# Bias rows of the experts on 128 rows, batch 1's choice of experts from the ordinary router, and K casts on ScalarE

### What is the reference?

```python
# third sublayer: attention, 32 query heads, 8 key/value heads of 16 features, RoPE, causal
qkv = x @ w_qkv.T + b_qkv
q, k = apply_rope(q), apply_rope(k)
attn = softmax(where(causal, q @ k.T / sqrt(16), -1e20))
x = layernorm(x + (attn @ v) @ w_o.T + b_o)
# fourth sublayer: mixture of 3 experts, 2 used
ratio = mean(|x[:, 153:]|) / (mean(|x[:, :153]|) + 1e-8)      # per batch
scores = softmax(concat([x, ratio]) @ gate_w + gate_b)        # per token
top_val, top_idx = top_k(scores, 2); top_val /= sum(top_val) + 1e-8
for i in range(2):
    j = top_idx[:, 0, i]            # the first token of a batch chooses the experts of all its tokens
    out += top_val[..., i] * (act_j(x @ w1[j] + b1[j]) @ w2[j] + b2[j])
# act_0 = tanh, act_1 = gelu, act_2 = silu
```

### What does the change do?

In the third sublayer the zeroing on POOL goes Qs and Ks first, then Vs, then Kop, each with its own signal. The casts of K into Kop for the first three tiles are done by ScalarE, and the layer norm apply of the earlier residual is put into exponential step 31. In the fourth, the bias operand has 128 rows (rows 0 and 32 filled, the rest zero) against 128 rows of ones; batch 1's choice comes from row 0 of its ordinary router, whose gate and logits products stand at steps 5 and 6 instead of 13 and 15; and the adding of an expert's output goes ahead of that step's weight splits.

```diff
--- before.py
+++ after.py
@@ -113,15 +113,16 @@
 
-XT1_AT, XT1_LO_AT = 5, 5
-GATE_AT, LGT_AT, LOGITS_AT, EXP_AT = (0, 13), (0, 13), (1, 15), (4, 16)
-RATIO_AT, FIRST_EXP_AT, RANK_AT, TOP_AT, BIAS_AT = 4, 4, 7, (9, 17), 16
-BIAS_LOAD_AT = 13
+XT1_AT, RATIO_AT, STRENGTH_AT = 2, 5, 1
+GATE_AT, LGT_AT, LOGITS_AT, EXP_AT = (0, 5), (0, 5), (2, 6), 6
+RANK_AT, SELECT_AT, TOP_AT, BIAS_AT = 7, 8, (9, 10), 17
+BIAS_LOAD_AT = 15
+SPLIT_AT = 9
 
 def split_up_to(j):
 
-    return min(j + AHEAD + 1, NM if j > RANK_AT else STEP["pre", 2, 0])
+    return min(j + AHEAD + 1, NM if j > SPLIT_AT else STEP["pre", 2, 0])
 
 def max_unit(p, u):
@@ -135,6 +136,9 @@
 
 MAXSEQ = [(p, u) for p in range(PAIRS) for u in range(2 if p < EARLY else 3)]
 NMAX = len(MAXSEQ)
+
+INIT = (1, 4)
+INIT_K = 3
 ALONE = 16
 NEXP = 6 * NKV
 GP = PAIRS // 4
@@ -180,6 +184,7 @@
 
 OUT_AT = 3
+LN_AT = 31
 R_STRENGTH, R_RATIO, R_EXP, R_RANK = 33, 39, 42, 45
@@ -316,18 +321,19 @@
         sel, m_end = region(m_end, [(f"sel{i}", [P, E], F32) for i in range(B)])
         nsel, m_end = region(m_end, [(f"nsel{i}", [P, E], F32) for i in range(B)])
         bsel, m_end = region(m_end, [(f"bsel{i}", [P, 4, FE], F32) for i in range(B)])
-        g, m_end = region(m_end, [(f"g{i}", [P, T, E], F32) for i in range(18)])
-        wt = [g[16], g[17]]
+        gs, m_end = region(m_end, [(f"g{i}", [P, T, E], F32) for i in range(2 * 17)])
+        gs = [gs[0:17], gs[17:34]]
+        wt = [gs[0][16], gs[1][16]]
         wslot, m_end = region(m_end, [(f"wslot{i}", [P, T], F32) for i in range(2 * B)])
         (mvl, sdl, rsl), m_end = region(m_end, [("mvl", [P, T, 2], F32), ("sdl", [P, T], F32), ("rsl", [P, T], F32)])
-        (b2r,), m_end = region(m_end, [("b2r", [BR + 1, 2, H], F32)])
+        (b2r,), m_end = region(m_end, [("b2r", [P, 2, H], F32)])
         assert m_end <= pf_end
         ex, m_end = region(pf_end + 2 * HT * H * 4, [(f"ex{i}", [P, S], F32) for i in range(FE)])
         ea, m_end = region(m_end, [(f"ea{i}", [P, S], F32) for i in range(FE)])
         eb, m_end = region(m_end, [(f"eb{i}", [P, S], F32) for i in range(3)])
         eah, m_end = region(m_end, [(f"eah{i}", [P, S], F32R) for i in range(FE)])
         eal, m_end = region(m_end, [(f"eal{i}", [P, S], F32R) for i in range(FE)])
-        b2p, m_end = region(m_end, [(f"b2p{i}", [BR + 1, 2, H], F32R) for i in range(B)])
+        b2p, m_end = region(m_end, [(f"b2p{i}", [P, 2, H], F32R) for i in range(B)])
         assert m_end <= a_end - 2 * HT * S * 4
         ps = ctx.enter_context(nc.psum_tensor("ps", [P, 8, 512], F32))
@@ -549,9 +555,7 @@
             for b in range(B):
                 if b == 0:
                     pool.wait_ge(s_fdn, NI * B)
-                    nc.gpsimd.memset(f32(Kop[:]), 0.0)
-                    nc.gpsimd.memset(Vs[:, :, :, HD:VW], 1.0).then_inc(s_init, 1)
-                if b:
+                else:
                     pool.wait_ge(s_o, NKV * b)
                     pool.wait_ge(s_on, 4 * b)
                 for q in Qs:
@@ -560,6 +564,9 @@
                     nc.gpsimd.memset(f32(k[:, :, 3 * HD + 2:HR]), 0.0)
                     last = nc.gpsimd.memset(f32(k[:, :, 3 * HD:3 * HD + 2]), -1.0)
                 last.then_inc(s_init, 1)
+                if b == 0:
+                    nc.gpsimd.memset(Vs[:, :, :, HD:VW], 1.0).then_inc(s_init, 1)
+                    nc.gpsimd.memset(f32(Kop[:]), 0.0).then_inc(s_init, 1)
                 for t in range(T):
                     bt = b * T + t
@@ -697,7 +704,7 @@
                 n += 2
                 if b == 0:
                     tp_hi(("A1", 0))
-                act.wait_ge(s_init, b + 2)
+                act.wait_ge(s_init, INIT[b])
 
                 def q_operands(t):
                     for k in range(4):
@@ -706,11 +713,22 @@
                         evac(Qop[:, 4 * k:4 * k + 4, t * P:(t + 1) * P],
                              ps[:, ob + u % 4, :].rearrange("p (a q) -> p a q", a=4), s_eq)
+                def k_operands(t):
+                    u = 5 * (b * T + t) + 4
+                    act.wait_ge(s_init, INIT_K)
+                    act.wait_ge(s_tq, u + 1)
+                    src = ps[:, ob + u % 4, :].rearrange("p (a q) -> p a q", a=4)
+                    for s in range(2):
+                        last = nc.scalar.activation(Kop[HR * s:HR * s + HR, s::2, t * P:(t + 1) * P],
+                                                    src[HR * s:HR * s + HR], ACT.Identity)
+                    last.then_inc(s_ek, 1)
+
                 ob = A1O
                 for t in range(T):
                     bt = b * T + t
                     if t:
                         q_operands(t - 1)
+                        k_operands(t - 1)
                     if t == 1:
                         ln_std(("F0", 1) if b == 0 else ("A1", 0))
                     act.wait_ge(s_rot, bt + 1)
@@ -829,11 +847,10 @@
                 if j in LGT_AT:
                     act.wait_ge(s_lgT, LGT_AT.index(j) + 1)
                     evac(lgT[:], ps[:, AUX, :], s_lgTe)
-                if j in EXP_AT:
-                    act.wait_ge(s_sh, EXP_AT.index(j) + 1)
-                    nc.scalar.activation(g[1][:], g[0][:], ACT.Exp).then_inc(s_ex, 1)
-                if j == FIRST_EXP_AT:
-                    first_exp(1)
+                if j == EXP_AT:
+                    for b in range(B):
+                        act.wait_ge(s_sh, b + 1)
+                        nc.scalar.activation(gs[b][1][:], gs[b][0][:], ACT.Exp).then_inc(s_ex, 1)
                 if j == XT1_AT:
                     tp_hi(("M", 1))
                 if j == BIAS_AT:
@@ -946,18 +963,23 @@
                 nc.vector.scalar_tensor_tensor(base0[:, 0, :], gb[:, 0, :], rat[:, 0:1], gb[:, 1, :], ALU.mult,
                                                ALU.add).then_inc(s_ratr, 1)
                 dve.wait_ge(s_ratr, b + 1)
+
+            def first_shifted():
+
                 step(tt(rt0[0:1, 3:6], rt0[0:1, 0:3], base0[0:1, 0, :], ALU.add))
                 step(nc.vector.reduce_max(rt0[0:1, 6:7], rt0[0:1, 3:6], AX.X))
                 nc.vector.tensor_scalar(rt0[0:1, 8:11], rt0[0:1, 3:6], rt0[0:1, 6:7], None,
                                         ALU.subtract).then_inc(s_z0, 1)
-            def ranks(b):
-
-                dve.wait_ge(s_e0, b + 1)
+            def first_probs():
+
+                dve.wait_ge(s_e0, 1)
                 step(nc.vector.reduce_sum(rt0[0:1, 15:16], rt0[0:1, 12:15], AX.X))
                 step(nc.vector.reciprocal(rt0[0:1, 16:17], rt0[0:1, 15:16]))
                 step(nc.vector.tensor_scalar(rt0[0:1, 20:23], rt0[0:1, 12:15], rt0[0:1, 16:17], None, ALU.mult))
-                a, c, d = (rt0[0:1, k:k + 1] for k in (20, 21, 22))
+
+            def ranks(a, c, d):
+
                 lt = [rt0[0:1, k:k + 1] for k in (24, 25, 26)]
                 ge = [rt0[0:1, k:k + 1] for k in (28, 29, 30)]
                 tt(lt[0], a, c, ALU.is_lt)
@@ -990,18 +1012,24 @@
             def router_logits(b):
                 dve.wait_ge(s_lg, b + 1)
+                g = gs[b]
                 logits = ps[:, AUX, :].rearrange("p (t e) -> p t e", t=T)[:, :, 0:E]
                 step(tt(g[2][:], logits, base0[:].to_broadcast([P, T, E]), ALU.add))
                 nc.vector.reduce_max(g[3][:, :, 0:1], g[2][:], AX.X).then_inc(s_lgr, 1)
                 dve.wait_ge(s_lgr, b + 1)
                 tt(g[0][:], g[2][:], bc(col(g[3], 0)), ALU.subtract).then_inc(s_sh, 1)
-            def top_two(b):
-
+            def probabilities(b):
+
+                g = gs[b]
                 dve.wait_ge(s_ex, b + 1)
                 step(nc.vector.reduce_sum(g[3][:, :, 1:2], g[1][:], AX.X))
                 step(nc.vector.reciprocal(g[3][:, :, 2:3], g[3][:, :, 1:2]))
                 step(tt(g[4][:], g[1][:], bc(col(g[3], 2)), ALU.mult))
+
+            def top_two(b):
+
+                g = gs[b]
                 a, c, d = (col(g[4], k) for k in range(3))
                 tt(col(g[6], 0), a, c, ALU.max)
                 step(tt(col(g[6], 1), a, c, ALU.min))
@@ -1015,7 +1043,7 @@
 
             def expert_weights(b):
-                w = wt[b]
+                w, g = wt[b], gs[b]
                 tt(g[14][:], rank0[b][:, None, :].to_broadcast([P, T, E]), bc(col(g[11], 0)), ALU.mult)
                 step(tt(g[15][:], rank1[b][:, None, :].to_broadcast([P, T, E]), bc(col(g[11], 1)), ALU.mult))
                 step(tt(w[:], g[14][:], g[15][:], ALU.add))
@@ -1122,11 +1150,12 @@
                     dve.wait_ge(s_xb, b)
                     add_y(last_key, 0, last_x, 4 * Y["A1", b - 1])
                 dve.wait_ge(s_a1d, 64)
-                dve.wait_ge(s_init, b + 2)
+                dve.wait_ge(s_init, INIT[b])
                 pb, ob = A1P, A1O
                 def k_operands(t):
                     u = 5 * (b * T + t) + 4
+                    dve.wait_ge(s_init, INIT_K)
                     dve.wait_ge(s_tq, u + 1)
                     src = ps[:, ob + u % 4, :].rearrange("p (a q) -> p a q", a=4)
```

(52 more changed lines are left out.)

### What did one profiled run look like?

The page is one execution under the profiler, slowest core; times in us unless marked ns, Lnnn a source line. Parts: engine busy times, 40 slices in busy tenths (PEclk is TensorE's granted clock), DMA queues, the critical chain, the costliest instruction groups (busy, mean ns, idle before and its releaser), DMA issues. The chain is left out here.

```text
span 716.5 us, 8697 instructions
## 1 busy us (share of the span) xinstructions
PE 644.1 (90%) x3256; PEld 477.0 (67%) x3256; DVE 457.7 (64%) x758; ACT 342.3 (48%) x570; POOL 84.5 (12%) x135
## 2 busy tenths in 40 slices
PE   4889999999999999987798899868988799899896
PEld 3667888888888888876354448754554477587574
DVE  3687725333645333579887846888876979673855
ACT  3655554333443333334065681530757645965840
POOL 2120000000000000121222341102333400000000
PEclk9999999999999999989999999998999899899899
DMA  7702223322132232000000030000000040132121
GB/s 264 262 1 84 93 89 98 117 93 88 58 119 89 88 96 94 1 0 1 2 3 4 6 145 1 1 0 3 2 3 4 1 148 31 44 118 75 53 80 59
DMA packets 14710, 45.06 MB, mean 63 GB/s; under 512 B 3144, under 2 KB 3656, under 8 KB 14160
## 3 DMA queue, kind: packets, MB, share of 16 engines
q1 hardware_dynamic: 14672, 44.57, 18.3%
HBM read 42.20 MB, written 2.10 MB: 62 GB/s over the span
## 5 line engine op out<-in xcount | busy, mean ns | idle before, releaser
L753 ACT ACTIVATE Pt<-ps 128x512 f32<-128x512 f32 (+1 forms) x176 | 85.7, 566 | 33.5 <-PE ps L1591 26.6
L1370 PE MATMUL ps<-XTh,fwh 128*128 128x512 f32 x224 | 88.3, 394 | 0.0
L1371 PE MATMUL ps<-XTh,fwl 128*128 128x512 f32 x224 | 88.3, 394 | 0.0
L1372 PE MATMUL ps<-XTl,fwh 128*128 128x512 f32 x224 | 88.3, 394 | 0.0
L1144 DVE TENSOR_REDUCE mtok<-ps 128x2 f32<-128x1024 f32 x64 | 68.1, 1084 | 25.0 <-PE ps L1545 24.1
L868 DVE TENSOR_TENSOR fwl<-raw,fwh 128x1536 fp32r<-128x1536 f32 x28 | 49.2, 1756 | 44.2 <-ACT fwh L592 44.0
L582 POOL TENSOR_SCALAR_AFFINE_SELECT Pt<-Pt 128x256 f32<-128x256 f32 (+1 forms) x96 | 49.3, 518 | 110.6 <-ACT Pt L753 110.5
L1091 DVE TENSOR_TENSOR hh<-sg,ps 128x512 f32<-128x512 f32 x28 | 19.3, 688 | 60.2 <-PE ps L1372 60.1
L592 ACT ACTIVATE hhi<-hh 128x512 fp32r<-128x512 f32 x28 | 17.7, 633 | 82.2 <-DVE hh L1091 82.2
L592 ACT ACTIVATE fwh<-raw 128x1536 fp32r<-128x1536 f32 x28 | 41.6, 1486 | 25.0 <-PE ps L1372 25.0
L1542 PE MATMUL ps<-Kop,Qop 128*128 128x384 f32 (+1 forms) x128 | 43.1, 420 | 10.4 <-DVE mtok L1144 6.0
(11 more groups left out here) (275 smaller groups left out, 1373.5 us busy)
## 6 DMA issues: line engine op xcount, KB each, us to landing
raw<-in_w_ffn SPq DMA_DIRECT2D x28, 768.0 KB, 4.3
raw<-in_w_moe SPq DMA_DIRECT2D x32, 256.0 KB, 2.7
raw<-in_w_qkv SPq DMA_DIRECT2D x5, 768.0 KB, 4.4
xT<-in_xT SPq DMA_DIRECT2D x2, 1024.0 KB, 8.9
xs<-in_x SPq DMA_DIRECT2D x2, 1024.0 KB, 10.2
raw<-in_w_o SPq DMA_DIRECT2D x4, 512.0 KB, 3.4
out<-xs SPq DMA_DIRECT2D x8, 256.0 KB, 2.6
bo<-in_bo SPq DMA_DIRECT2D x2, 256.0 KB, 6.4
```

The source lines that it names most:

```text
L753: nc.scalar.activation(Pt[gg % 2][:, UO[u] + a * w:UO[u] + (a + 1) * w], ps[:, EXP_BANK[n_u], 0:w], ACT.Exp, scale=SCALE1).then_inc(s_p, 1)
L1370: mm(out, lh, rh, start=first, stop=False)
L1371: mm(out, ll, rh, start=False, stop=False)
L1372: return mm(out, lh, rl, start=False, stop=last)
```

### How long did it take before?

| what | before |
|---|---|
| timed, median of 3 | 713.91 us |
| profiled execution | 718.24 us, span 716.5 us |
| PE busy / DVE / ACT / POOL | 90% / 64% / 48% / 12% |
| granted PE clock, mean | 0.961 |
| PE waits from 390 us on, for DVE Ks (L1185) | 3.9 us in 3 waits |
| ... for DVE xs (L1294) before a bias product | 2.3 us, 1 wait |
| ... for DVE rk (L969), for DVE OTl (L868), for ACT lgT (L592) | 1.7, 1.2 and 1.2 us |
| start to start of full matmuls in a row (610.48 to 610.71 us) | 0.23 us |
| DVE first-token logits of batch 1 (L937, L938) | 1.74 and 2.20 us |
| POOL zeroing of Kop (L552) | 3.53 us, from 301.57 us |

### Did it help?

The kernel now needs 2.5% less time.

| what | before | after |
|---|---|---|
| timed, median | 713.07 us (711.54 to 715.27, 4 runs) | 695.17 us (694.42 to 695.91, 4 runs) |
| ratio, 95% interval | | 0.9748 (0.971 to 0.9785) |
| profiled execution, span | 718.24 us, 716.5 us | 695.02 us, 693.3 us |
| granted PE clock, mean | 0.961 | 0.975 |
| first projection of the third sublayer to the gate product | 301.42 to 588.08: 286.7 us | 298.44 to 580.12: 281.7 us |

The kernel became 17.9 us faster. The two profiled executions are 23.2 us apart, since the one before was a long one of its kind (718.24 us at a granted clock of 0.961, where 20 later runs of the same kernel took 708.02 to 716.55 us at 0.963 to 0.982): 3.0 us lie ahead of the first changed instruction, where nothing was changed (a difference from one execution to the next), 5.0 us in the third sublayer and 15.2 us in the fourth.

A forecast was written before the change was run, and what follows sets the result against it. PE was taken to bound the kernel, with stalls and lower-clock stretches. Gains of 8 + 6 + 2 + 3 + 4 = 23 us, less some 4 for new waits, gave 695 us, range 686 to 706.

The forecast's parts named there:

- The bias products: Experts: each 33-row bias product fails to chain with its 128-row neighbours, 0.39 us extra, sixteen times, 6 us.
- The clock: Low granted clock over 10 and 18 us costs 3.4 and 5.0 us; half comes back, 4 us.
- Where the clock falls: Both low-clock stretches, granted 0.66 and 0.72, follow a PE wait and a train of bias products.
- The adding of an expert's output ahead of the splits: Experts: adding an output ahead of the weight splits takes away a 2.31 us wait, counted as 2 us.
- The router: Separate first-token router and waits for ranks and transposed tokens around 615 to 620 us go or move off path, 3 us.
- new waits: Batch 1's earlier gate, logits and ranks, in a tight order, should take back some 4 us.
- The third sublayer: Second attention, operands: 3.0 us from zeroing order plus about 2.5 us per batch from work moved off DVE, 8 us.
- The zeroing: First token tile of second attention: DVE's 3.03 us wait for POOL's zeroing of Ks goes with the order turned round.

### Why was the prediction right in its sum, and where its steps missed?

The main cause, shown: the bias operand on 128 rows and the new order of batch 1's router, both in the fourth sublayer, and a smaller part in the third. Built up one after the other, the kernel took 711.71 us before, 701.89 with only the operand on 128 rows, 701.90 with the adding moved ahead too, 698.66 with the router's new order too, and 695.17 with the third sublayer's part as well: 9.8, 0.0, 3.2 and 3.5 us. The other way round, beside 711.31 us before, the third sublayer's part alone gave 704.51, with the router's order and the adding it was 697.35, and with the operand last 695.17: 6.8, 7.2 and 2.2 us. So every part but the adding gave time both ways, and how much depends on what is there already. (Within each chain the times come from different sets of runs, so a difference of 2 or 3 us is near their noise.) In the profiles the fourth sublayer became 15.2 us shorter, of the 20.2 us in the changed parts. Net of low clock (the length less what the granted clock lacks to 1) this is 4.5 to 4.8 us for the operand (116.0 to 111.5 us, and 120.0 to 115.2), 4.0 to 4.3 us for the router's order (120.0 to 116.0, and 115.3 to 111.0); the low clock itself is 6.7 us less, of which the timed runs show only a part.

- **The bias products.** The claim was that a 33-row product doesn't chain with its 128-row neighbours, at 0.39 us each, 6 us in all. The mechanism was right: with nothing but the operand on 128 rows, four products went from 1.31 to 0.93 us and the kernel took 701.89 us, beside 711.71. The size was a little off in the profiles, 4.5 to 4.8 us, about 0.3 us each; timed, it is open between 2.2 us (as the last part) and 9.8 us (as the first). The Trainium skill, "TensorEngine Tiling (Array Packing)", section "Key Properties", states that a change of tiling mode drains TensorE. The idle time of the weight loads, 0.36 us ahead of each 33-row one and 0.24 us behind it, where 128-row ones have 0.04 us, agrees with that; that a 33-row operand is run in another mode is not shown by a run here.
- **The clock.** The claim was that both stretches of low clock (8.4 us) follow a PE wait and a train of bias products, with half of it given back. In the two profiles 6.7 us came back. But the execution profiled before was a long one (718.24 us, where 20 later runs of that kernel took 708.02 to 716.55): over the timed runs, a run's span times what its mean granted clock lacks to 1 is 18.7 us on average in 34 runs with 33 rows and the router's old order, and 16.2 us in 20 runs of the five other kernels, so over the whole kernel 2.5 us came back, less than the 4 that were claimed.
- **Where the clock falls.** That a PE wait goes ahead held. Take a slot's four bias products and the full ones between them as a train: eight profiles have twelve trains with a PE wait of 1.2 to 2.3 us ahead of them. With 33 rows the granted clock fell from its upper level (2.4 GHz) to the lower (1.2 GHz) at five of six, by 3.4 to 5.1 us each; with 128 rows at one of six, by 1.7 us, in the changed kernel itself. At the twelve other trains of the first three slots, with waits of at most 0.7 us, it fell at none, though six of those have 33 rows. So the gaps alone did not bring it down, and a wait alone seldom did. The train can hardly be the whole reason either: full products in a row went from 0.23 to 0.43 us start to start, in those five, already 1.0 to 2.3 us behind the train's first product, after one or two of its four bias products. What the gaps add to the wait is not shown. The Trainium skill, "TensorE: Matmul & The Clock Gate", section "A second HAM failure mode: psum-queue depth-cycling", tells of a bf16 kernel in which frequent short idles between groups of matmuls make the clock go down and up. The trace agrees only in part: gaps with a wait ahead of them went with falls at five of six trains here, the same gaps without one at none.
- **Counting twice.** The operand alone gave 9.8 us and everything but the operand 14.4 us (711.71 to 697.35), but all together 17.9 us: 6.3 us less than their sum. The clock is a part of that. By the same measure as above, taking the old operand away gave back 2.2 us of low clock in the kernel before (18.5 to 16.3) and none in the changed one (15.8 to 16.6). The rest is not explained, and the intervals of these times, some 4.5 us to either side of the 9.8, could hold it.
- **The adding of an expert's output ahead of the splits.** The claim was that it takes a 2.31 us wait away, 2 us. This failed: alone it gave 711.10 us beside 711.31, ratio 0.9998 (0.997 to 1.0025), and on top of the 128-row operand 701.90 beside 701.89. The wait went from 2.31 to 1.7 us and no further: 1.0 us of it is the adding of the first tile, for which PE's bank waits, and 0.7 us is DVE still at a split of the activations that was not moved; only one weight split of 0.6 us had stood in between.
- **The router.** The claim was 3 us from the first-token router and the waits around it, less 4 for new waits. It gave 4.0 to 4.3 us in the profiles and 3.2 us timed (701.90 to 698.66), and the new waits hardly came. The PE waits that stood around it before, 1.2 (lgT), 0.9 (rk), 0.8 (ea) and 1.2 us (OTl), make 4.1; after, only one of 0.8 us, for the layer norm's output, stands there.
- **The third sublayer.** The claim was 8 us: 3.0 for the zeroing and 2.5 per batch for the K casts and the layer norm apply. It gave less: 281.7, 280.1 and 281.7 us in three profiles with the change, and 286.7, 284.8, 285.6, 288.9 and 281.0 without, on average 4.2 us; timed 6.8 us as the first part (704.51 beside 711.31) and 3.5 us as the last (698.66 to 695.17). The zeroing was mis-sized: 3.0 us of DVE's wait for POOL hid a wait for PE's projection, and 1.1 us was left. The work that was moved to ScalarE came back in part as waits: in batch 0's operand phase DVE waits 6.8 us for ScalarE's part of K, where it waited 2.0. That phase, from the first projection to the last K cast, still went from 40.1 us (341.50 - 301.42) to 36.3 (334.76 - 298.44). Then the row maxima ran at a granted clock of 0.54 for 15 us, and from the start of the last K cast to that of the last product for them it took 65.4 us, where it was 62.4. The same fall, of 13.6 us at the same place, stands in the profile with only the third sublayer changed, and not in the third profile with this third sublayer (63.3 us there). One of the five with the third sublayer as before has half of it, of 6.8 us. Whether the change makes it more likely is open; over the whole third sublayer the low clock is 13.7 us in each of these three profiles and 13.7 us on average in the five others.

The sum, 695 us against 695.17, was met by luck, because the errors offset. By the profiles, 8 us claimed for the third sublayer, 2 us for the adding and 6 us for the operand were too much by about 7 us together; the router, forecast at 3 less 4 us and measured at some 4, and the clock's 6.7 us in place of 4 gave about 8 more. With the 2.5 us of clock that the timed runs show, the measured parts make 15 to 16 us, near the 16.1 and 16.5 us of the two chains; the 17.9 us were measured beside other runs of the kernel before (713.07 us).

### What carries over to other kernels?

Small products that are strewn among wide ones (a bias, a mask, a sum) are best given the same number of rows as their neighbours, with zeros: here a full product took no longer than its neighbours, and in the profiles 0.3 us went for each of sixteen. Before a wait is counted as gain, ask what stands right behind it: the wait for POOL hid one for PE (1.1 us came of 3.0), and of the wait for the adding only one split of 0.6 us stood in the place that was changed. Where two edits both take away idle time ahead of a fall of the clock, count what the clock gives back once. And take what it gives back from many runs: one pair of profiles said 6.7 us here, 54 timed runs 2.5.

### What had not been expected

- The clock's loss is not additive: in the fourth sublayer 33 rows with the router order of before lost 5.1 to 8.6 us in three profiles, while 128 rows with that order (1.7 and 0 us) and 33 rows with the changed order (0 us, one profile) lost next to none.
- The clock can fall in a place one time and not the next with the same instructions: at the first slot's train it fell in two of three profiles. In the changed kernel it fell at 631 us behind a wait of 1.95 us though no 33-row product is left, while behind 2.31 us in another kernel with 128 rows it did not. What tips it is left open.
- A part that nothing was changed in differed by up to 8 us between profiles (the third sublayer as before: 281.0 to 288.9 us), as much as the change was to bring there. Most of that is the clock: less the low clock of each (8.5 to 18.8 us) the five lie at 270.1 to 273.7 us, and the three with the change at 266.4 to 268.0, apart from them.
